# Turning per-query maxima into rows with one bf16 matmul group instead of an fp32 and a bf16 one

### What does this kernel compute?

```python
attn = jnp.einsum('bqhd,bkhd->bhqk', q, k) / jnp.sqrt(jnp.asarray(hd, x.dtype))
attn = jax.nn.softmax(attn, axis=-1)
attn_out = jnp.einsum('bhqk,bkhd->bqhd', attn, v).reshape(B, S, D)
```

### What does the change do?

For each pair of heads VectorE used to write the negated maximum in fp32 and the plain maximum in bf16 (beside a column of zeros). TensorE multiplied both with an identity and summed: row 0 became minus the maximum, row 1 minus the maximum plus its bf16 rounding; the copy to bf16 then gave the two parts. Now VectorE writes the negated maximum in fp32 and in bf16 and subtracts the two, which gives the low part in bf16; TensorE turns the two bf16 columns with one product for each tile of queries. The subtraction waits for the two reductions. The one-off turn of the left-over queries stays as it was.

```diff
-ORDER = ("SSDSGADSuSDSGASDSADSSGADSSuDAGDSSADSTGDSA"
-         "SDSGASSDASDSAGSSDADSGSADSSAvDASSGTSSDA"
-         "SDAGSuSDSuDASSGADSSASDGASSlDSASSDAGSADTOSD"
-         "SGSASDSADSASGSDSADSASGDSSADSgSGAOODSSTxAxD"
-         "SSGADSSxAdDxSdSGOASxDSASDASGSDSAxSSDAGSTSDAx"
-         "SSDAxGSSASxDAmSOSDSAGSDASSDGSADSSddADGTSDSA"
-         "SDSGASDSADdSASGDSSADSASSGDSASASTSSeOrA"
-         "SSASSeASASOSSAySSAySSeyASzASSAAO")
+ORDER = ("vDSGSSDSADGASSDuSDSGASDSASDAGuSDuDSSATSGDSA"
+         "SDSAGSDSADSGuDSADSAGSSDADSOSATSGSDSADSSGA"
+         "SDSASDSAGSSDASDSGADSSlATSDSASGSDASDSgAG"
+         "SSDASDSGASDASSOSDAxGSSADSASDSGxASTSDSAxD"
+         "SASGSDSAdxSDSdOxAxAGdSSDSDSAGSDSASDSATSSxGAD"
+         "SASxDSGSASDSADSSxAGDSSmASSDASGDSASDSTGdAD"
+         "SADSSdGOSDASDASGDSSADSGSASDSASASSTOOrSA"
+         "SSASeSeAASSeSSOASSAyyySSASAzSSSAAO")
...
-        max_hi = sb("max_hi", [P, NP0, 5, 2], BF16)
+        max_rows = sb("max_rows", [P, NP0, 5, 2], BF16)
...
-                    pe.wait_ge(joined, 2 * (p + 2))
+                    pe.wait_ge(joined, 2 + 3 * (p + 1))
                     pe.wait_ge(ident_made, 1)
                     for a in range(3):
                         cols = slice(A0 + P * a, A0 + P * (a + 1)) if a < 2 else slice(0, GLOB)
-                        for first in (True, False):
-                            for g in range(2):
-                                rows, t = (slice(0, P), 2 * a + g) if a < 2 else (slice(GLOB * g, GLOB * (g + 1)), 4)
-                                left = neg_max[rows, p, t:t + 1].broadcast_to([rows.stop - rows.start, SHIFT]) if first \
-                                    else max_hi[rows, p, t, :]
-                                mm = pe.matmul(ring(j)[64 * g:64 * g + SHIFT, cols], left,
-                                               (ident if first else ident_bf)[rows, rows], start=first, stop=not first)
+                        for g in range(2):
+                            rows, t = (slice(0, P), 2 * a + g) if a < 2 else (slice(GLOB * g, GLOB * (g + 1)), 4)
+                            mm = pe.matmul(ring(j)[64 * g:64 * g + SHIFT, cols], max_rows[rows, p, t, :], ident_bf[rows, rows],
+                                           start=True, stop=True)
...
-            dve.memset(max_hi[:, :, :, :], 0.0).then_inc(hi_zeroed, 1)
...
-                dve.wait_ge(hi_zeroed, 2)
+                dve.wait_ge(hi_zeroed, 1)
...
                 dve.tensor_reduce(neg_max[:, p, :], found, AX.X, ALU.max, negate=True).then_inc(joined, 1)
-                dve.tensor_reduce(max_hi[:, p, :, 1], found, AX.X, ALU.max).then_inc(joined, 1)
+                dve.tensor_reduce(max_rows[:, p, :, 0], found, AX.X, ALU.max, negate=True).then_inc(joined, 1)
+                dve.wait_ge(joined, 2 + 3 * p + 2)
+                dve.tensor_tensor(max_rows[:, p, :, 1], neg_max[:, p, :], max_rows[:, p, :, 0], ALU.subtract).then_inc(joined, 1)
```

More of the change, by code:

```diff
@@ L86 @@
 TURN_LAG = 3
-ORDER = ("SSDSGADSuSDSGASDSADSSGADSSuDAGDSSADSTGDSA"
-         "SDSGASSDASDSAGSSDADSGSADSSAvDASSGTSSDA"
-         "SDAGSuSDSuDASSGADSSASDGASSlDSASSDAGSADTOSD"
-         "SGSASDSADSASGSDSADSASGDSSADSgSGAOODSSTxAxD"
-         "SSGADSSxAdDxSdSGOASxDSASDASGSDSAxSSDAGSTSDAx"
-         "SSDAxGSSASxDAmSOSDSAGSDASSDGSADSSddADGTSDSA"
-         "SDSGASDSADdSASGDSSADSASSGDSASASTSSeOrA"
-         "SSASSeASASOSSAySSAySSeyASzSASSAAO")
+ORDER = ("vDSGSSDSADGASSDuSDSGASDSASDAGuSDuDSSATSGDSA"
[6 more added lines that the diff above has]
+         "SSASeSeAASSeSSOASSAyyySSASAzSSSAAO")
 def lay_out_loop():
```

### Where does the old version spend its time?

How to read it: one execution, slowest core, us unless ns; L and a number is a source line. 1 busy time by engine, 2 the same in 40 slices (tenths; PEclk the granted TensorE clock), 3 DMA queues, 4 the chain that set the end, 5 groups by cost and what they waited for, 6 DMA issues and landing times.

```text
span 243.6 us, 5008 instructions; the slowest of 8 cores (240.6 to 243.6 us)
## 1 busy us (share of the span) xinstructions
PE 217.9 (89%) x1791; PEld 105.6 (43%) x1791; DVE 171.2 (70%) x450; ACT 150.7 (62%) x291; POOL 104.7 (43%) x174
## 2 busy tenths in 40 slices
PE   6389875898999999999999899999889989999994
PEld 6254342322323234243233223557384546555682
DVE  3797654699998699999998997551582355585632
ACT  4339256686777786868986888554522665645720
POOL 5146888999999829920000190030000033222420
PEclk9959999999999999999999999999997999999999
DMA  5941376654000299950003500000000000000000
GB/s 139 178 69 25 99 150 133 107 96 69 3 0 4 44 203 305 214 193 0 3 0 122 141 4 0 4 0 3 0 0 3 0 0 0 0 4 0 4 0 22
DMA packets 11926, 14.26 MB, mean 59 GB/s; under 512 B 2573, under 2 KB 10302, under 8 KB 11390
## 3 DMA queue, kind: packets, MB, share of 16 engines
q1 hardware_dynamic: 10546, 13.05, 23.7%
q10 hardware_dynamic: 1356, 0.90, 1.4%
HBM read 8.21 MB, written 0.40 MB: 35 GB/s over the span
## 4 chain that ended last, share of the span: by engine, by line
PE 68%; DVE 17%; ACT 7%; issue 3%; DMA 3%; SPq 0%; DVEq 0%; ACTq 0%
PE ps L1039 12%; DVE tile_max L1170 10%; PE ps L1027 8%; PE ps L895 7%; PE ps L1521 4%; PE ps L1494 3%; DMA x_sb<-x_in 3%; PE ps L1505 3%; PE ps L1469 3%; PE ps L891 3%; PE ps L975 3%; PE ps L1005 2%; PE ps L985 2%; PE ps L929 2%; PE ps L1463 2%
## 5 line engine op out<-in xcount | busy, mean ns | idle before, releaser
L813 ACT ACTIVATE probs<-ps 128x656 f32<-128x656 f32 x128 | 85.5, 717 | 29.3 <-PE ps L1027 28.5
L1170 DVE TENSOR_REDUCE tile_max<-ps 128x1 f32<-128x512 f32 x140 | 88.5, 685 | 6.8 <-PE ps L895 5.3
L1039 PE MATMUL ps<-probs,arena 128*9 128x328 f32 x512 | 47.5, 442 | 0.4 <-ACT probs L813 0.2
L1436 POOL TENSOR_TENSOR rot_x<-rot_x,rinv 128x408 f32<-128x408 f32 x16 | 13.9, 866 | 56.5 <-DVE rinv L1662 56.4
L1027 PE MATMUL ps<-qop,arena 64*128 64x328 bf16 x256 | 35.4, 305 | 1.4 <-ACT probs L813 1.1
L895 PE MATMUL ps<-arena,qop 64*128 64x512 bf16 x128 | 24.4, 379 | 5.1 <-DVE scan_max L1271 2.2
L1027 PEld LDWEIGHTS ps<-qop,arena 64*128 64x128 bf16 x256 | 11.7, 93 | 30.4 <-ACT probs L813 17.1
L1592 ACT ACTIVATE rot_x<-rot_x,nmax 128x204 f32<-128x204 f32 x32 | 14.6, 457 | 13.2 <-DVE nmax L1656 13.2
L689 POOL TENSOR_TENSOR partsK<-partsK,xqT 128x1024 f32<-128x1024 f32 x3 | 7.0, 2378 | 33.8 <-DMA partsK<-gate_rows 33.8
L895 PEld LDWEIGHTS ps<-arena,qop 64*128 64x128 bf16 x128 | 7.2, 93 | 21.9 <-DVE tile_max L1170 15.7
L1656 DVE CUSTOM_DVE_ANT_0 rot_x<-ps,masks 128x204 f32<-128x204 f32 x32 | 10.6, 368 | 5.9 <-PE ps L1494 4.8
(11 more groups left out here) (214 smaller groups left out, 369.8 us busy)
## 6 DMA issues: line engine op xcount, KB each, us to landing
arena<-partsK SPq DMA_DIRECT2D x42, 64.0 KB, 2.4
wqkv_sb<-wqkv_in SPq DMA_DIRECT2D x1, 1536.0 KB, 10.9
partsK<-gate_rows SPq DMA_DIRECT2D x1, 1536.0 KB, 7.9
w_in<-rot_x SPq DMA_DIRECT2D x2, 528.0 KB, 5.5
x_sb<-keep_in SPq DMA_DIRECT2D x1, 1056.0 KB, 10.8
x_sb<-x_in SPq DMA_DIRECT2D x4, 256.0 KB, 8.2
arena<-ones SPq DMA_DIRECT2D x2, 512.0 KB, 11.8
we_sb<-we_in SPq DMA_DIRECT2D x1, 512.0 KB
```

The source lines that it names most:

```text
L813: act.activation(probs[:, e % NPROBS, :, :], exp_ps[e % 2], ACT.Exp, scale=SC0).then_inc(probs_ready, 1)
L1039: mm = pe.matmul(av_ps[32 * j:32 * j + SUM, :], vst[:, KPS * kk + i, 2 * p + g, :], probs[:, (2 * s + i) % NPROBS, g, :], start=(kk == 0), ...
L1170: dve.tensor_reduce(to, ring(j), AX.X, ALU.max).then_inc(ring_drained, 1)
L1436: pool.tensor_tensor(p, p, rinv1[:, n % NSLOT, :].unsqueeze(2).broadcast_to([P, 2, KW]), ALU.mult)\
```

### How long did it take before?

| what | us |
|---|---|
| time, median of 3 runs | 244.1 (243.81 to 250.89) |
| the profiled execution | 245.4, span 243.6 on its slowest core |
| busy TensorE (matmul) | 217.9 |
| busy VectorE | 171.2 |
| busy ScalarE | 150.7 |
| busy GpSimd | 104.7 |

### What was predicted before the run?

Layer 0's loop was taken as set by TensorE, with VectorE close behind. From 244.1 us: minus 3.9 (fp32 products), plus 0.5 (VectorE's extra operations), minus 0.2 (new order) gives 240.5 us, range 238.0 to 243.6.

### Did it help?

The kernel now needs 4.1% more time.

The changed kernel takes 254.18 us (median of 4 runs, 253.47 to 258.39) against 244.26 us before: a ratio of 1.0412, with a 95% interval of 1.038 to 1.0445. Some executions of either kernel fall into a slower state, in which one half of the cores runs at a lower clock; every ratio here compares only executions outside it. The change makes the kernel 4% slower, where 1.5% faster was forecast.

A forecast was written before the change was run, and what follows sets the result against it.

The forecast's parts named there:

- priced the new subtraction at 0.25 us: VectorE, each pair of heads: one more small operation and a wait before it, about 0.25 us more, an estimate.
- TensorE sets the loop, so work taken off it counts: Layer 0 loop, about 46 to 170 us: removing fp32 products saves about 0.55 us a turn, at most 3.9 us.
- The chain of waits: Waits that set the loop's pace: TensorE's turn holds 0.88 us on it, in seven of the eight turns.
- 3.6 us net: Sum of all terms: 3.9 us saved, 0.5 us added by VectorE, 0.2 us saved by the order.
- The longer join: VectorE's added operation and wait: exposed before the first turn, partly where VectorE sets the pace; together some 0.5 us.
- The order was taken as neutral: New order moves the same reductions between the same products; TensorE has little idle time to give back: 0.2 us gain.
- The way named for a slower time: VectorE becomes the bound; seven or eight late reductions each hold a bank about 0.7 us: 246 us; no own chance given.

### Why was the prediction wrong?

Forecast: 240.5 us. Measured: 254.18 us, 4.1% over the time before.

**The main cause was not in the forecast at all:** the new subtraction on VectorE, and in the new order the router's too, wait until the multiplication that GpSimd is running ends, and TensorE waits behind them. The forecast priced the new subtraction at 0.25 us with its wait, from the reduction beside it (0.16 us). The price is right for seven of the eight pairs of heads. But a reduction of 20 columns reads one tensor, and the subtraction reads two, both in SBUF; for the fourth pair it falls into GpSimd's multiplications on 1784 columns (3.9 to 4.0 us each) and ends only when the running one does: 3.81 us. The new order puts the router's subtraction into the next of them, another 3.71 us. That VectorE stands still holds TensorE up too (0.38 us of work in 4.2 us), and it works at the half clock, 0.50, for some 8 us behind that. With GpSimd's multiplications cut into eight pieces each, all else as in the changed kernel, it took 244.99 us: 9 of the 10 us are this collision and what follows from it. The same cut does nothing to the kernel before (244.35 us, ratio 0.9996). The trace of the kernel before had both halves of the collision: GpSimd's first operation on 1784 columns from 90.10 to 94.09 us, and that pair's join at 90.55 us.

**"TensorE sets the loop, so work taken off it counts" failed in size.** The products did shrink nearly as read, from 0.88 to 0.40 us a turn, and 3.9 us were forecast from it. With the new join and turn in the old order, GpSimd's operations cut, the kernel took 246.35 us, and 246.61 us with all fp32 products done again as idle work: nothing that shows. Within that, from the first to the eighth copy of turned rows, cores at the full clock took 107.3 to 108.0 us without the fp32 products and 108.4 to 108.6 us with them, so the work was worth about 1.1 us there. The rest lay in a shadow: a share of 94 to 98% busy says that the stretch is full, not which wait ends last at the turn, and there two reductions, 1.28 us together, stand on VectorE between the join and the copy of the rows, whatever TensorE does. The chain of waits ran over seven turns on TensorE, which does not say that VectorE waited as long for each. In the kernel before, that copy waited for TensorE four times, 2.6 us together, 1.05 of them at the first turn; that was the bound on the gain to be read.

**The half clock was not in the forecast either.** In the same pair of kernels, with the short turn three of eight cores fell to 0.50 near 62 and 141 us and took 110.5 to 110.9 us for that stretch, 3 us more than the others; with the fp32 products done again none fell there. With the whole change and GpSimd's operations cut, one core stayed at the full clock all through the loop and took 106.0 us, 1.4 us less than before; the seven others, six of them at the half clock for some 3 us between 140 and 146 us, took 107.3 to 107.7 us. So without the collision the change holds a gain of about 1.4 us in the loop, where the forecast had 3.6 us net, and the clock takes it back. That is one core of one execution, and no run removed these falls alone.

**The longer join was mis-sized, since its pace-setter was.** From the join's start to the next reduction VectorE needed 0.19 us before (60.22 to 60.41) and 0.40 us after (58.57 to 58.97): 0.21 us more, near the 0.25 forecast. The kernel before:

```profile
60.22 0.18 DVE L1221 TENSOR_REDUCE neg_max<-tile_max 128x5 f32<-128x20 f32 x1
60.32 0.18 DVE L1222 TENSOR_REDUCE max_hi<-tile_max 128x5 bf16<-128x20 f32 x1
60.41 1.28 DVE L1170 TENSOR_REDUCE tile_max<-ps 128x1 f32<-128x512 f32 x2
```

The forecast let 0.5 us of eight of them show. With all of TensorE's old work done again, so that the longer join is nearly all that remains of the change, the kernel took 246.61 us against 244.58 us, 2.0 us more (eight times 0.21 is 1.7).

**The order was taken as neutral (0.2 us gain).** In the kernel before, the new order alone costs 4.7 us (248.61 against 243.9 us), and 2.4 us (246.67 against 244.24 us) when GpSimd's operations are cut; that rest, ratio 1.010, is the order's own. Yet with the new join and turn it costs nothing more: both parts together, cut, stand at 1.0044, below either alone. So the order fits the shorter turn; what in the order does so no run shows.

**The way named for a slower time** was VectorE as the bound, with late reductions, at 246 us. VectorE does set the pace at the turn, but without the collision the whole change stands at 244.99 us, short of that way's time, and the 9 us beyond came from a wait that no busy share shows.

### What carries over to other kernels?

Before a VectorE operation is added, ask what it reads and what GpSimd is running then: two tensors from SBUF beside a long two-input GpSimd operation cost the rest of that operation, and the trace of the kernel before shows that operation's place and length. Long GpSimd operations beside a busy VectorE are best cut into short pieces: here that cost nothing and took 9 us off a bad case. Price work taken off an engine by the waits that other engines had for it, at the place where it stood, not by the busy share of the stretch. And compare cores at the same granted clock before a gain is called absent: here one of about 1 us was there, and the half clock hid it.

### What did the runs show of the hardware?

- The wait lasts to the end of the GpSimd operation that is running: 3.81 us behind one of 3.93 us, 0.59 us behind one of 0.66 us. Both have two inputs. Inside a GpSimd operation with one (128x512, 59.94 to 61.50 us in the changed kernel) the same subtraction, at 60.69 us, took 0.17 us; on each of the eight cores two subtractions lay so and took as much. There is one exception: with the new join and turn alone and GpSimd's operations cut, a subtraction on core 4 began at 73.66 us together with a one-input operation of 2.84 us and took 1.13 us. GpSimd's own time did not change (3.93 to 3.99 us with and without a waiting VectorE).
- The router's first addition, with one input in PSUM, took 0.17 us at 90.44 us (in the changed kernel with the subtractions in one-tensor form), inside GpSimd's operation from 88.80 to 92.78 us; reductions from PSUM kept their 0.67 to 0.69 us. What waited went from SBUF to SBUF, with two tensors or with one of 8 fp32 columns.
- The profile books the wait as the operation's duration, so VectorE looks 99% busy while it does nothing. The sign is one instruction far over the median of its group: 169/170/3811 ns for the eight subtractions.
- A piece of 223 columns takes GpSimd 0.66 us, so eight take up to 5.3 us where the whole took 3.98 us, and the kernel did not feel it.
